# Attention on one core: sums and fill tiles spread over the units, exponentials of 1024 columns, maxima of 512 columns in two banks

## The edit

Scores get two buffers of two banks each, and one exponential takes both tiles of a unit (1024 columns); a score waits for the exponential two units earlier. Maxima keep two banks instead of four: each half of 512 keys is a tile of its own with a reduction of its own, and a last small reduction joins the halves and negates them. Matmul of a half waits for the reduction of the half two before it. The multiplication with v moves from two units after a key tile's first unit to four (key tiles 0 and 1 both at unit 4), the row sums are made in three parts in units 15 to 17 and 31 to 1, the inversion comes two units later, half of the output tiles move from group 0 to group 1, the transposes of x go in twos into units 1 to 4 of group 2, on the banks of the maxima, and the maxima begin at unit 3, 4, 6 or 4 by group.

```diff
-    M_FIRST, M_UNITS = 3, 25
+    M_FIRST, M_END = (3, 4, 6, 4), 28
     R_UNIT = 29
+    MIX_UNITS = {4: (0, 1), 6: (2,), 8: (3,), 10: (4,), 12: (5,), 14: (6,)}
+    TURN_UNITS = {1: (0, 1), 2: (2, 3), 3: (4, 5), 4: (6, 7)}
-    def max_tiles(e):
+    def max_tiles(g, e):
-        odd = [u for u in range(M_FIRST, M_FIRST + M_UNITS) if u % 2]
-        twice = MAXES - M_UNITS
+        units = range(M_FIRST[g], M_END)
+        odd = [u for u in units if u % 2]
+        twice = MAXES - len(units)
         double = {odd[i * len(odd) // twice] for i in range(twice)}
...
         if g == 0:
-            tiles = [("v", 6, 2), ("v", 7, 2)] + [("q", t, 2) for t in range(4)]
+            tiles = [("v", 6, 3), ("v", 7, 3)]
             if not is_first(b):
-                tiles += [("o", t, 2) for t in range(TILES)]
+                tiles += [("o", t, 3) for t in range(TT)]
+            tiles += [("q", t, 3) for t in range(4)]
+            ends = {"v": HALF_UNITS - 3, "q": 25}
         if g == 1:
-            tiles = [("q", t, 2) for t in range(4)]
+            if not is_first(b):
+                tiles = [("o", t, 3) for t in range(TT, TILES)]
+            tiles += [("q", t, 3) for t in range(4)]
+            ends = {"o": HALF_UNITS - 2, "q": 25}
...
+        limits = {HALF_UNITS - 2, R_UNIT - 1, UNITS - 2}
+        closed = {0, 1, 2, HALF_UNITS - 1, HALF_UNITS, HALF_UNITS + 1, UNITS - 1}
...
-        score_ps = psum("score_ps", [P, PAIR, CHUNK])
-        max_ps = psum("max_ps", [P, 2, HALVES, CHUNK])
+        score_ps = psum("score_ps", [P, 2, PAIR, CHUNK])
+        max_ps = psum("max_ps", [P, HALVES, CHUNK])
...
-                nc.scalar.activation(probs[:, kt % RING, PAIR * pair + i], score_ps[:, i], ACT.Exp,
+                nc.scalar.activation(probs[:, kt % RING, PAIR * pair:PAIR * pair + PAIR], score_ps[:, e % 2], ACT.Exp,
                                      scale=exp_scale[:, 0:1]).then_inc(exp_made, 1)
...
             def row_maximum(n, t):
-                dve.wait_ge(m_ready, n * MAXES + t + 1)
-                if t == 0:
-
+                for kh in range(HALVES):
+                    tile = t * HALVES + kh
+                    dve.wait_ge(m_ready, n * MAXES * HALVES + tile + 1)
+                    if tile == 0:
+
+                        need(dve, maxed, n)
+                    nc.vector.tensor_reduce(half_max[:, t, kh:kh + 1], max_ps[:, kh], AX.X, ALU.max
+                                            ).then_inc(half_maxed, 1)
+                if t == MAXES - 1:
+
+                    dve.wait_ge(half_maxed, (n + 1) * MAXES * HALVES)
                     need(dve, rows_turned, n)
-                nc.vector.tensor_reduce(row_max[:, t:t + 1], max_ps[:, t % 2], AX.XY, ALU.max, negate=True
-                                        ).then_inc(maxed, 1)
+                    nc.vector.tensor_reduce(row_max[:], half_max[:], AX.X, ALU.max, negate=True).then_inc(maxed, 1)
...
-                need(pe, maxed, n * MAXES + t - 1)
-                for kh in range(HALVES):
-                    last = nc.tensor.matmul(max_ps[:, t % 2, kh], queries[0:3 * HEAD, parity, j, qt * P:(qt + 1) * P],
-                                            keys[0:3 * HEAD, parity, j, kh * CHUNK:(kh + 1) * CHUNK],
-                                            start=True, stop=True)
-                last.then_inc(m_ready, 1)
+                need(pe, half_maxed, (n * MAXES + t) * HALVES + kh - 1)
+                nc.tensor.matmul(max_ps[:, kh], queries[0:3 * HEAD, parity, j, qt * P:(qt + 1) * P],
+                                 keys[0:3 * HEAD, parity, j, kh * CHUNK:(kh + 1) * CHUNK],
+                                 start=True, stop=True).then_inc(m_ready, 1)
...
-                need(pe, exp_made, n * SCORES + PAIR * e + i - 1)
+                need(pe, exp_made, n * UNITS + e - 1)
...
-                        tiles = list(max_tiles(e)) if has_next(b, g) else []
+                        tiles = [(t, kh) for t in max_tiles(g, e) for kh in range(HALVES)] if has_next(b, g) else []
                         score(n, g, e, 0)
-                        for t in tiles[:1]:
-                            max_scores(b, g, n + 1, t)
+                        score(n, g, e, 1)
+                        for t, kh in tiles[0:1]:
+                            max_scores(b, g, n + 1, t, kh)
+                        for t in turns(b, g, e):
+                            if t >= HALVES:
+                                pe.wait_ge(x_split, (b + 1) * 2 * KT + t - HALVES + 1)
+                            turn(b + 1, t, max_ps[:, t % HALVES])
                         taken = fill(b, g, n, plan[e][0], taken)
-                        score(n, g, e, 1)
-                        for t in tiles[1:]:
-                            max_scores(b, g, n + 1, t)
+                        for t, kh in tiles[1:3]:
+                            max_scores(b, g, n + 1, t, kh)
                         taken = fill(b, g, n, plan[e][1], taken)
-                        if e % (2 * BLOCK) == 0:
-                            if e > 0:
-                                part = e // (2 * BLOCK) - 1
-                                weigh(b, n, g, part // BLOCKS, part % BLOCKS)
-                            elif has_previous(b, g):
-                                weigh(b, n - 1, (g - 1) % GROUPS, 1, BLOCKS - 1)
+                        for t, kh in tiles[3:]:
+                            max_scores(b, g, n + 1, t, kh)
+
+                        half, at = e // HALF_UNITS, e % HALF_UNITS
+                        for kt in MIX_UNITS.get(at, ()):
+                            weigh(b, n, g, half, kt)
+                        if at == HALF_UNITS - 1:
+                            wait_taken(*taken)
+                            sum_tile(n, half, POOLED)
                         if e == HALF_UNITS:
-                            wait_taken(*taken)
-                            sum_up(n, 0)
+                            weigh(b, n, g, 0, KEY_TILES - 1)
+                            sum_tile(n, 0, KEY_TILES - 1)
+                        if e == HALF_UNITS + 1:
+                            sum_pooled(n, 0)
                             taken = (b, g, n, "s", 0)
```

## The program it belongs to

```python
q = split(lora_linear(x, Wq, bq, Bq, Aq))
k = split(lora_linear(x, Wk, bk, Bk, Ak))
v = split(lora_linear(x, Wv, bv, Bv, Av))
scores = einsum('bhqd,bhkd->bhqk', q, k) * SCALE
attn = softmax(scores, axis=-1)
out = einsum('bhqk,bhkd->bhqd', attn, v)
return lora_linear(merge(out), Wo, bo, Bo, Ao)
```

## Baseline

| | before |
|---|---|
| median of 3 runs | 3065.5 us (3063.37 to 3065.89) |
| profiled execution | 3068.29 us, span 3066.5 us |
| TensorE matmul busy | 2652.9 us, 87% |
| VectorE busy | 1618.0 us, 53% |
| ScalarE busy | 1163.0 us, 38% |
| GpSimd busy | 1007.3 us, 33% |

### Its profile

One profiled execution on the slowest core, in us unless ns is written; L12 is line 12 of the kernel. 1 busy time (PEld: TensorE's weight loads), 2 busy tenths in 40 slices (PEclk: granted clock), 3 DMA queues, 4 the chain that ended last, 5 costly groups with the idle time before them and its releaser, 6 DMA issues. The chain is left out here.

```text
span 3066.5 us, 36319 instructions
## 1 busy us (share of the span) xinstructions
PE 2652.9 (87%) x13043; PEld 1268.1 (41%) x13043; DVE 1618.0 (53%) x2058; ACT 1163.0 (38%) x1825; POOL 1007.3 (33%) x555
## 2 busy tenths in 40 slices
PE   7999920999999946888899889998899886999998
PEld 6888820555555522222233223323233212444443
DVE  3555569544447454556456655666456623344334
ACT  2221211222222211466555655566555661222221
POOL 0000025000000011467676756767666692000000
PEclk9999965999999958899999999999999998999999
DMA  3121122310102031121211221021211202000100
GB/s 124 42 82 55 55 91 75 129 31 28 55 27 81 18 106 41 42 80 32 83 29 42 97 69 43 22 88 35 86 38 28 94 1 112 28 28 28 51 31 28
DMA packets 88287, 172.95 MB, mean 56 GB/s; under 512 B 10944, under 2 KB 11072, under 8 KB 87744
## 3 DMA queue, kind: packets, MB, share of 16 engines
q1 hardware_dynamic: 84576, 166.10, 16.6%
q10 hardware_dynamic: 3552, 4.79, 0.5%
HBM read 107.57 MB, written 63.05 MB: 56 GB/s over the span
## 5 line engine op out<-in xcount | busy, mean ns | idle before, releaser
L1621 ACT ACTIVATE att_probs<-att_score_ps,att_exp_scale 128x512 f32<-128x512 f32 x1024 | 679.8, 686 | 517.3 <-PE att_score_ps L1868 506.5
L1714 DVE TENSOR_REDUCE att_row_max<-att_max_ps 128x1 f32<-128x1024 f32 x512 | 610.4, 1220 | 309.9 <-PE att_max_ps L1851 308.0
L1522 POOL TENSOR_TENSOR att_prob_sums<-att_prob_sums,att_probs 128x1024 f32<-128x1024 f32 x256 | 597.2, 2356 | 23.0 <-ACT att_probs L1621 22.4
L1868 PE MATMUL att_score_ps<-att_queries,att_keys 98*128 98x512 f16 x1024 | 389.2, 390 | 64.2 <-ACT att_probs L1621 42.6
L1851 PE MATMUL att_max_ps<-att_keys,att_queries 96*128 96x512 f16 x1024 | 318.1, 394 | 81.8 <-DVE att_row_max L1714 44.7
L836 POOL TENSOR_TENSOR ffn_var_eps<-ffn_moments,ffn_eps 128x4 f32<-128x4 f32 x16 | 3.2, 198 | 1007.1 <-DVE ffn_moments L940 1007.1
L1882 PE MATMUL att_mix_ps<-att_probs,att_v 128*32 128x512 f32 x2048 | 280.1, 619 | 3.8 <-DVE att_z L1744 3.4
L1868 PEld LDWEIGHTS att_score_ps<-att_queries,att_keys 98*128 98x128 f16 x1024 | 97.0, 98 | 401.8 <-ACT att_probs L1621 284.4
L1518 POOL TENSOR_TENSOR att_prob_sums<-att_probs 128x1024 f32<-128x1024 f32 x64 | 151.0, 2363 | 312.8 <-ACT att_probs L1621 312.7
L869 ACT ACTIVATE ffn_gated<-ffn_gate_ps,gate_scale 128x512 f32<-128x512 f32 x96 | 66.2, 690 | 380.8 <-PE ffn_up_ps L1024 377.8
L973 DVE TENSOR_TENSOR ffn_hidden<-ffn_up_ps,ffn_gated 128x512 f32<-128x512 f32 x88 | 60.8, 690 | 258.8 <-ACT ffn_gated L869 258.8
(11 more groups left out here) (213 smaller groups left out, 4770.1 us busy)
## 6 DMA issues: line engine op xcount, KB each, us to landing
ffn_x_tok<-after_stage SPq DMA_DIRECT2D x16, 1024.0 KB, 7.7
att_x_tok<-after_stage SPq DMA_DIRECT2D x16, 1024.0 KB, 8.8
att_queries<-att_query_rows SPq DMA_DIRECT2D x32, 384.0 KB, 4.9
att_keys<-att_key_rows SPq DMA_DIRECT2D x32, 384.0 KB, 6.0
ternary_raw<-in_L_ffn_w SPq DMA_DIRECT2D x3, 2816.0 KB, 18.1
ret_x_t<-in_L_attn_x_T SPq DMA_DIRECT2D x8, 1024.0 KB, 7.2
ret_x_tok<-in_L_attn_x SPq DMA_DIRECT2D x8, 1024.0 KB, 5.4
after_stage<-ret_total SPq DMA_DIRECT2D x8, 1024.0 KB, 5.1
```

The lines of the kernel that those rows point to most:

```text
L1522: nc.gpsimd.tensor_tensor(sums, sums, probs[:, kt % RING, heads], ALU.add).then_inc(pooled, 1)
L1621: nc.scalar.activation(probs[:, kt % RING, PAIR * pair + i], score_ps[:, i], ACT.Exp, scale=exp_scale[:, 0:1]).then_inc(exp_made, 1)
L1714: nc.vector.tensor_reduce(row_max[:, t:t + 1], max_ps[:, t % 2], AX.XY, ALU.max, negate=True).then_inc(maxed, 1)
L1868: nc.tensor.matmul(score_ps[:, i], keys[:, g % 2, j, kt * P:(kt + 1) * P], queries[:, g % 2, j, half * CHUNK:(half + 1) * CHUNK], start=Tr ...
```

## Timing with the edit

The kernel now needs 2.0% more time.

| | before | after |
|---|---|---|
| median of 4 runs | 3064.43 us (3062.62 to 3065.89) | 3124.7 us (3120.86 to 3128.2) |
| span of the profiled execution | 3066.5 us | 3120.9 us |
| ratio | | 1.0199, 95% interval 1.0186 to 1.0212 |

The account below looks back on a forecast made before the run. TensorE, taking its units in order, was taken to bound the attention. Waits removed (-52 us), third halves (+62) and transposes (+7) gave +17 us: 3082 us, range 3020 to 3130.

Parts of the forecast that it names:

- Direction and main mechanism: Slower by 17 us (chance 0.52): in units with two tiles, TensorE's third half waits for the first half's reduction, +62 us.
- the saving on exponentials: At TensorE's scores, two score buffers take away about 35 of the 38.8 us of waits for exponentials.
- which halves wait for maxima: Third halves wait about 0.5 us in some 33 units with two tiles of a batch, about 125 in all: +62 us.
- the bursts of VectorE: TensorE's 35.7 us of waits from VectorE's inverting and normalising stay about as they are.
- units with two tiles: Units with four halves of maxima, some 33 a batch, where the third half waits about 0.5 us: +62 us.
- The later start of the maxima: In three of four groups it saves some 17 of the 22.0 us of TensorE's waits for the keys' DMA.
- The transposes: Done in twos on two banks, they add perhaps 7 us.

## Review

### Why the time rose by 60 us where 17 were forecast

**The main cause.** The maxima lost two of their four PSUM banks. In a kernel with sums, fills, transposes and maxima in their new places, exponentials of 512 columns and 1024 reductions of 512 columns, going from four banks for maxima to two, with nothing else altered, moved the time from 3061.84 to 3141.98 us, 2.6% by the ratios to the kernel before on the same chip. TensorE's waits for maxima went from 16 to 110 us, counted by the matmuls' start times over the first 15 of the 16 steps, as are all waits below where nothing else is said. The changed kernel shows 113 us of such waits against 41 before. TensorE takes its work in order, so each of these waits holds up everything behind it.

**Direction and main mechanism were right.** The prediction said that in a unit with two tiles, four halves of maxima, the third half would wait for the reduction of the first, about 1.2 us after the first half's start. In the trace of one such unit the third half started 1.17 us after the first, with TensorE idle for 0.57 us of that and VectorE idle for 1.06 us just before its first reduction. It isn't VectorE's total load: with four banks, 1024 reductions of 682 ns cost nothing (ratio 0.9998 to the kernel before, interval 0.9988 to 1.0009).

The Trainium skill, Perfetto Trace Analysis, section Matmuls, advises that independent matmul groups rotate through different PSUM banks so that the evacuation of one overlaps the next group; the fall from 110 to 16 us of waits with two more banks agrees.

**The first failed step: the saving on exponentials.** The prediction took away 35 us of the scores' 38.8 us of waits, because two buffers put a score two units behind its exponential. By idle time shown, the scores' wait did go, by 37.7 us (38.8 to 1.1), but 19.0 us came back as waits of the mixing with v, which needs the same exponentials. By start times, scores and mixing together fell from 56.7 to 32.8 us, 24 us. The timelines at unit 30 of a group 1 before (first) and of a group 2 after (second) show it:

```profile
1729.43 0.27 ACT L1638 ACTIVATE att_max_rows<-att_fill_ps 32x128 f16<-32x128 f32 x1 [0.53 <-PE att_fill_ps L1858]
1729.73 0.53 ACTq L1631 DMA_DIRECT2D att_queries<-att_max_rows  x1
...
1730.44 0.69 ACT L1621 ACTIVATE att_probs<-att_score_ps,att_exp_scale 128x512 f32<-128x512 f32 x1 [0.75 <-PE att_score_ps L1868]
...
1731.19 0.39 PE L1868 MATMUL att_score_ps<-att_queries,att_keys 98*128 98x512 f16 x1 [1.44 <-ACT att_probs L1621]
```

```profile
1826.84 0.27 ACT L1643 ACTIVATE att_max_rows<-att_fill_ps 32x128 f16<-32x128 f32 x1 [0.43 <-PE att_fill_ps L1875]
1827.13 0.53 ACTq L1636 DMA_DIRECT2D att_queries<-att_max_rows  x1
...
1827.84 1.11 ACT L1626 ACTIVATE att_probs<-att_score_ps,att_exp_scale 128x1024 f32<-128x1024 f32 x1 [0.74 <-PE att_score_ps L1885]
...
1829.01 1.06 PE L1900 MATMUL att_mix_ps<-att_probs,att_v 128*32 128x512 f32 x8 [1.43 <-ACT att_probs L1626]
```

ScalarE writes the rows of maxima in unit 29, issues their DMA (0.53 us on its queue) and starts its next exponential about 1 us after the rows. Before, a score met that delay and waited 1.44 us; after, TensorE runs two units of scores ahead and meets it at the mixing, 1.43 us. More buffers moved the wait to the next reader.

**The second: which halves wait for maxima.** Predicted were 62 us more, all at third halves, some 125 of them at 0.5 us each; the bursts of VectorE, which inverts the row sums and normalises, were to cost what they had. Measured are 72 us more (41 to 113), and they are made up otherwise:

- Third halves outside unit 19 wait 54.8 us in 109 cases, 0.50 us each. That the size fits is in part luck: the working left the first half's own 0.21 us out of what covers the round trip, but took two or three other matmuls between the first half and the second where the trace has 1.4 on average.
- Second and fourth halves, which the sum put at nothing, wait 33.3 us in 119 cases. Where a fourth half stands right behind a third that waited, the reduction that it waits for ends about 0.6 us later than the third's (1790.92 and 1791.52 in the timeline of the result).
- The third half of unit 19, where VectorE inverts and normalises first, waits 21.9 us in 11 cases. The same burst cost the kernel before 26.0 us in 15 cases, in unit 18.
- First halves wait 3.0 us; before, all 41.0 us stood there.

The prediction also tied the loss to units with two tiles. That was too narrow: with the halves dealt evenly, two or three to a unit, the waits stayed at 117 us and the time at 3121.94 us. What counts is how much of TensorE's own work lies between a half and the half two later. With the third half of those evenly dealt units put behind the mixing, the waits fell to 75 us and the ratio to the kernel before from 1.0194 to 1.0124 (3097.57 us).

**The third: smaller terms.** The later start of the maxima saved 10 us of the waits for the keys' DMA (23.2 to 13.2), not 17. Output tiles, which the sum left out, wait 11 us more for VectorE to read the tile ahead (3.8 to 14.5). The transposes wait 5 us more, close to the 7 forecast. Maxima +72, exponentials -24, DMA -8, output tiles +11 and transposes +5 make +56 us; all waits together rose by 49 us, since some smaller ones shrank.

**What the rest of the change did.** The new places of sums, fills, transposes and maxima alone, with the old banks, took 3072.91 us (ratio 1.0035); on top of the new banks they made no difference to the time (1.0199 with and without). Against the kernel with two banks and exponentials of 512 columns (1.0255), the changed kernel (1.0199) is about 0.55% or 17 us better; the two differ in the exponentials with their buffers and in where the second score and the halves stand in a unit, and how the 17 us divide between these wasn't tried.

**What stays open.** The kernel before with the changed banks and exponentials alone took 3122.83 us, though its waits rose by only 24 us and its first 15 steps by 52. It spent 136 us of the first 15 steps at 1.2 GHz instead of 67, which agrees with a further loss; why its clock was lower for longer than the changed kernel's (48 us) was not settled. Two banks against four were compared with exponentials of 512 columns alone; with those of 1024 four banks for maxima weren't tried.

### What to carry to other kernels

When PSUM banks are moved from one use to another, price the use that loses them: take one round trip of writer and reader from the trace (here 1.17 us) and compare it with the writer's own work until it wants the same bank again, for every place where it does. Look also for other work of the reader that can stand in front of its read; here that made 2.0 us of wait out of 0.5. If a wait on a slow producer goes away by buffering, look for the next instruction that reads the same result; here 19 of 38 us reappeared there. If the banks can't be had, order the writer's other work so that it fills the round trip: one move of the third half gave back about 21 us.

### What the runs showed of the hardware that was not expected

With four banks, two reductions of 512 columns for each tile were no worse than one of 1024, although VectorE's work grows by some 150 ns a tile (two of 682 ns for one of 1218): 3061.84 us against 3072.91 us in the same spread, waits for maxima 16 against 27 us. By the code, the shorter reduction can start when its own half is written and frees its own bank sooner. Waits need not be what made the 11 us, as all waits together differ by 3 us over the first 15 steps: the run with the longer reductions also spent 94 us of them at 1.2 GHz, the other 71 us. The Trainium skill, Perfetto Trace Analysis, section Optimizing Scalar/DVE Operations, says that where such an engine isn't saturated but causes bubbles elsewhere, breaking up its instructions may let work complete sooner; the fall of the waits for maxima from 27 to 16 us agrees.
